# The entry of two single-head attention layers: input transposes and group moments ahead of the weights' norms

## The chip, the cores and the metric

One core of a Trainium2 chip runs the whole program: four attention layers in one launch. The metric is the device time of one execution in microseconds (us). TensorE (PE in the profile, PEld for its weight loads), VectorE (DVE), ScalarE (ACT), GpSimd (POOL) and the DMA queue of SyncE (SP) each run their own instruction list, and meet in semaphores.

## The reference, cut to what matters

The input is 4 batches of 48 x 48 = 2304 tokens with 128 channels. Two multi-head layers (8 heads of 16 channels) come first and two single-head layers after them. The change lies in the entry of the single-head layers, each of which computes, for each batch:

```python
xg = inputs.reshape(B, H, W, GROUPS, C // GROUPS)          # GROUPS = 32, so 4 channels a group
mean = jnp.mean(xg, axis=(1, 2, 4), keepdims=True)
var = jnp.var(xg, axis=(1, 2, 4), keepdims=True)
xn = ((xg - mean) * jax.lax.rsqrt(var + EPS)).reshape(B, H, W, C)
x = xn * gamma + beta
q = jnp.einsum('bhwc,cd->bhwd', x, wq) + bq                # and k, v in the same way
attn = jax.nn.softmax(jnp.einsum('bic,bjc->bij', q, k) * scale, axis=-1)
out = jnp.einsum('bij,bjc->bic', attn, v).reshape(B, H, W, C)
proj = jnp.einsum('bhwc,cd->bhwd', out, wo) + bo
return proj + inputs
```

## The kernel before, in words

The input X stays in SBUF (128 partitions x 72 tiles of 128 channels) from the first layer to the last; each layer updates it in place. `multi_head_layers` is one block of instruction lists, `single_head_layers` the next; a barrier of all engines lies between two blocks. So when the single-head block starts, X is complete in SBUF, while the weights of its two layers are not: SP loads them in 20 DMAs (lines 1025 to 1029).

A round is one batch of one layer; there are 8. In each round the 2304 tokens are prepared in 6 chunks of 384, and then attended in 6 chunks of 384 queries. The preparation of a round runs between the attention steps of the round before (table `PREPARE`); that of the first round has nothing to run between and stands by itself, in the order of `ORDER`:

- X, 6 chunks: TensorE transposes three tiles into a PSUM bank (line 1335), ScalarE copies them to `xt` (1098), VectorE takes the statistics of each channel (1163).
- M and G: VectorE joins the statistics to a mean and a variance (1167). A matmul with a matrix of group averages gives the group mean (1339), VectorE forms the second moment about it (1173), a second matmul averages that over the group (1342). GpSimd builds the matrix of averages at the block's start (1035 to 1042; semaphore `cset`).
- VectorE then finds the inverse root by four Newton steps on one column (`group_scale`, 1179 to 1193; the last instruction multiplies by gamma) and normalises `xt` to `ht` in three thirds of 768 tokens (`normalised`, 1201 and 1203).
- K and Q, 6 chunks each: a matmul of weights and `ht` (1345), ScalarE scales it and adds a bias (1104), and GpSimd splits the result into two float16 parts (1064 and 1066). There are four buffers between ScalarE and GpSimd, so chunk n waits for the split of chunk n - 4.
- V, 6 chunks: matmuls (1349), and VectorE adds the bias (1208).

Then come scores (1295), maxima (1133) and exponentials (1080) of the first queries.

Ahead of all this stand the scales. Keys and queries are scaled by powers of two which balance their sizes, found from the squared norms of the weights: GpSimd squares the weights after all 20 loads have landed (1047, 1048; semaphore `squares_set`), TensorE sums the squares in eight small matmuls (1355) into PSUM bank `Tb` 0, and VectorE works out exponents, scales and biases in nine small instructions (1239 to 1255; `scaled`, then `scales_set`). TensorE starts with the norms, VectorE with the chain of scales, ScalarE waits for `scales_set` ahead of everything.

GpSimd's order in the block is: matrix of averages, wait for the weights, squares, then for each round the output bias added to the whole batch of X, in one instruction (1055, which waits until the round's transposes are done), and the 12 splits.

The two `Tb` banks are used in turn. `TURNS` lists their users in order, beginning with the norms; a user waits (`bank_free`) until the one two places ahead has been emptied. For the second chunk of X that one is the norms, and the wait is for `scaled`.

Of the kernel before, what the change touches and what calls it, by code (L numbers as in the profile page):

```python
# [830 lines left out]
def single_head_layers(nc, X, ident, ins, L, NB):  # L831

    T = L // P
    NQC = L // QC
# [6 lines left out]
    LAYERS = len(LAYER_WEIGHTS)  # L841
    N_WEIGHT_DMAS = sum(len(w[k]) for w in LAYER_WEIGHTS for k in w)
    SCALE = C ** -0.5
    KW = [BANK] * (L // BANK) + ([L % BANK] if L % BANK else [])
    NK = len(KW)
# [8 lines left out]
    with ctx:  # L854
# [9 lines left out]
        w_square = sb("w_square", [P, LAYERS, 2, C], F32)  # L864
        c_square = sb("c_square", [P, LAYERS, 4], F32)
        norm2 = sb("norm2", [P, LAYERS, 2], F32)
# [34 lines left out]
        S = ctx.enter_context(nc.psum_tensor("S2", [P, 5, BANK], F32))  # L901
        Tb = ctx.enter_context(nc.psum_tensor("Tb", [P, 2, BANK], F32))
        O = ctx.enter_context(nc.psum_tensor("O2", [P, BANK], F32))

        wl = sem("wl")
        cset = sem("cset")
        squares_set = sem("squares_set")
        norms_ready = sem("norms_ready")
        scale_chain = sem("scale_chain")
        scaled = sem("scaled")  # L910
# [79 lines left out]
            return kq_ready, lb * len(KQ) + KQ.index((kind, c)) + 1  # L990


        TURNS = [("norms",)] + [(0, kind, c) for kind, c in ORDER]
        for g in range(CHUNKS):
            for kt in range(T):
                TURNS.append((g, "T", kt))
# [10 lines left out]
        def bank_free(*turn):  # L1007

            before = TURNS[turn_no[turn] - 2]
            if before[0] == "norms":  # L1010
                return scaled, 1
            if before[1] == "T":
                return moved(before[0], before[2])
            if before[1] == "Y":
                return x_done, before[0] + 1
            return emptied(*before)
# [57 lines left out]
        @block.scalar  # L1074
        def _(act):
            def exp_tile(g, t):
                act.wait_ge(max_ready, g * QT + t + 1)
                if g >= 3:
                    act.wait_ge(x_done, g - 2)
                nc.scalar.activation(pr[:, g % 2, t, :], S[:].rearrange("p k n -> p (k n)")[:, 0:L], ACT.Exp,  # L1080
                                     bias=nmx[:], scale=UNLIFT, accum_out=den[:, g % 3, t:t + 1]).then_inc(pr_ready, 1)

            def move(g, kt):
                act.wait_ge(prT_ps, g * T + kt + 1)
                if g * T + kt >= RING:
                    act.wait_ge(pv, g * T + kt - RING + 1)
                nc.scalar.copy(prT[:, kt % RING, :], bank(g, "T", kt)[:, 0:QC]).then_inc(moved_act, 1)  # L1087

            def outputs(g):
                act.wait_ge(pv, (g + 1) * T)  # L1090
                if g:
                    act.wait_ge(y_ps, g)
                nc.scalar.copy(oT[:], O[:, 0:QC]).then_inc(oT_ready, 1)

            def prepare(lb, kind, c):
                if kind == "X":
                    act.wait_ge(xt_ps, lb * NQC + c + 1)
                    nc.scalar.copy(xt[:, c * QC:(c + 1) * QC], bank(lb, "X", c)[:, 0:QC]).then_inc(xt_ready, 1)
                if kind in "KQ":
                    n, layer, which = lb * len(KQ) + KQ.index((kind, c)), lb // NB, "QK".index(kind)  # L1100
                    act.wait_ge(kq_ps, n + 1)
                    if n >= WHOLES:
                        act.wait_ge(low, n - WHOLES + 1)
                    nc.scalar.activation(whole[:, n % WHOLES, :], bank(lb, kind, c)[:, 0:QC], ACT.Identity,
                                         bias=qk_bias[:, layer, which:which + 1],
                                         scale=qk_scale[:, layer, which:which + 1]).then_inc(kq_ready, 1)

            act.wait_ge(scales_set, 1)
            for kind, c in ORDER:
                prepare(0, kind, c)  # L1110
            for t in range(QT):
                exp_tile(0, t)
            for g in range(CHUNKS):
                for kt in range(T):
                    if kt == 0 and g:
                        outputs(g - 1)
                    if kt in ACT_MOVES:
                        move(g, kt)
                    if prepared(g, kt):
                        prepare(g // NQC + 1, *prepared(g, kt))  # L1120
                    if kt % PARTS == 0 and g + 1 < CHUNKS:
                        exp_tile(g + 1, kt // PARTS)
            outputs(CHUNKS - 1)
# [3 lines left out]
        def _(dve):  # L1127
# [33 lines left out]
            def channel_stats(lb, c):  # L1161
                dve.wait_ge(xt_ready, lb * NQC + c + 1)
                nc.vector.bn_stats(st[:, c, :], xt[:, c * QC:(c + 1) * QC]).then_inc(stats_in, 1)

            def channel_mean(lb):
                dve.wait_ge(stats_in, (lb + 1) * NQC)
                nc.vector.bn_aggr(mv[:], st[:]).then_inc(mean_in, 1)
                dve.wait_ge(mean_in, lb + 1)
                dve.wait_ge(mean_ps, lb + 1)
                nc.vector.tensor_copy(gmean[:], bank(lb, "M", 0)[:, 0:1])  # L1170
                nc.vector.tensor_tensor(dev[:], mv[:, 0:1], bank(lb, "M", 0)[:, 0:1], ALU.subtract).then_inc(mean_taken, 1)
                dve.wait_ge(mean_taken, lb + 1)
                nc.vector.scalar_tensor_tensor(second[:], dev[:], dev[:], mv[:, 1:2], ALU.mult, ALU.add).then_inc(second_in, 1)
# [38 lines left out]
            def behind(lb, c, part):  # L1212
# [18 lines left out]
                for kt in range(part * PARTS, (part + 1) * PARTS):  # L1231
                    if kt in PREPARE[c] and PREPARE[c][kt][0] == "V":
                        values(lb, PREPARE[c][kt][1])

            dve.wait_ge(norms_ready, 1)
            dve.wait_ge(squares_set, LAYERS + 1)
            nc.vector.tensor_tensor(norm2[:], Tb[:, 0, 0:2 * LAYERS].rearrange("p (l k) -> p l k", k=2), c_square[:, :, 2:4],
                                    ALU.add).then_inc(scale_chain, 1)  # L1240
            dve.wait_ge(scale_chain, 1)
            nc.vector.tensor_scalar(expo2[:], norm2[:].bitcast(I32), 23, None, ALU.logical_shift_right).then_inc(scale_chain, 1)
# [10 lines left out]
            nc.vector.tensor_scalar(qk_scale[:, :, 1], bits2[:, :, 1].bitcast(F32), LIFT, None, ALU.mult).then_inc(scaled, 1)  # L1253
            dve.wait_ge(scaled, 1)
            nc.vector.tensor_tensor(qk_bias[:], qk_scale[:], c_all[:, :, 2:4], ALU.mult).then_inc(scales_set, 1)
            for c in range(NQC):
                channel_stats(0, c)
            channel_mean(0)
            group_scale(0)
            for third in range(3):  # L1260
                normalised(0, third)
            for c in range(NQC):
                values(0, c)
# [15 lines left out]

        @block.tensor  # L1280
        def _(pe):
            pe.wait_ge(cset, 3)
            pe.wait_ge(squares_set, LAYERS + 1)

            def scores(g, t):
                lb, c = divmod(g, NQC)
                n = g * QT + t
# [37 lines left out]

            def prepare(lb, kind, c):
                layer, b = divmod(lb, NB)
                if (lb, kind, c) != (0, "X", 0):
                    pe.wait_ge(*bank_free(lb, kind, c))
                into = bank(lb, kind, c)  # L1330
                if kind == "X":
                    if layer:
                        pe.wait_ge(x_done, (lb - NB + 1) * NQC)
                    for t in range(QT):
                        mm = nc.tensor.transpose(into[:, t * P:(t + 1) * P], X[:, b * T + c * QT + t, :], ident[:])  # L1335
                    mm.then_inc(xt_ps, 1)
                if kind == "M":
                    pe.wait_ge(mean_in, lb + 1)
                    nc.tensor.matmul(into[:, 0:1], group_avg[:], mv[:, 0:1], start=True, stop=True).then_inc(mean_ps, 1)
                if kind == "G":  # L1340
                    pe.wait_ge(second_in, lb + 1)
                    nc.tensor.matmul(into[:, 0:1], group_avg[:], second[:], start=True, stop=True).then_inc(second_ps, 1)
                if kind in "KQ":
                    pe.wait_ge(ht_ready, lb * 3 + (c * QC + QC - 1) // THIRD + 1)
                    nc.tensor.matmul(into[:, 0:QC], w_all[:, layer, "QK".index(kind), :], ht[:, c * QC:(c + 1) * QC],  # L1345
                                     start=True, stop=True).then_inc(kq_ps, 1)
                if kind == "V":
                    for t in range(QT):
                        mm = nc.tensor.matmul(into[:, t * C:(t + 1) * C], ht[:, c * QC + t * P:c * QC + (t + 1) * P],  # L1349
                                              w_all[:, layer, 2, :], start=True, stop=True)  # L1350
                    mm.then_inc(v_ps, 1)

            for layer in range(LAYERS):
                for m in range(2):
                    mm = nc.tensor.matmul(Tb[:, 0, 2 * layer + m:2 * layer + m + 1], w_square[:, layer, m, :],
                                          c_square[:, layer, 0:1], start=True, stop=True)
            mm.then_inc(norms_ready, 1)
            for kind, c in ORDER:
                prepare(0, kind, c)
            for t in range(QT):  # L1360
                scores(0, t)
# [66 lines left out]
```

## Time and profile before

| what | us |
|---|---|
| median of 3 runs | 5101.62 |
| lowest and highest of them | 5100.43, 5101.71 |
| the profiled execution's own time | 5103.61 |
| its span in the trace | 5101.9 |
| start of the single-head block's first load | 3567.94 |

The times of rows and views are counted from the start of the span. The profiled execution has a time of its own, which differs a little from the median of the runs; the span is the part of it that the trace covers. Where a view names a releaser, it is the last semaphore for which the instruction waited.

### The profile page before, as it was taken

To read this page: it belongs to the slowest core of one execution; us is meant where nothing else is said; L and a number is where in the kernel's file an instruction comes from. 1 tells how busy PE (TensorE), PEld (TensorE's weight loads), DVE (VectorE), ACT (ScalarE), POOL (GpSimd) and SP (SyncE) were. 2 spreads that over 40 slices of the span, in tenths; PEclk is the share of its full clock that TensorE was granted. 3 is DMA by queue.
4 is the path that set the end of the run, shared out by engine and by line. 5 is a ranking of instruction groups with operands and counts; after the bars stand their busy time and mean duration, and the time that the engine had idled before them with its cause. 6 is when DMAs were issued, how large, how long until landed. Compare 5 with 4: busy or idle time off the path is not lost. (4 is left out here: it accounts for less than half of the span.)

```text
span 5101.9 us, 93250 instructions
## 1 busy us (share of the span) xinstructions
PE 4862.5 (95%) x36192; PEld 2002.9 (39%) x36192; DVE 3967.4 (78%) x5506; ACT 3499.9 (69%) x5402; POOL 733.6 (14%) x1256
## 2 busy tenths in 40 slices
PE   4999999999999999999999999998799999999998
PEld 2233233333323323332332333322466666666665
DVE  3988988998998898899889889995455555555554
ACT  1888888888888888888888888887344444444443
POOL 3011012111111111211111111001211011001000
PEclk7999999999999999999999999999899999999999
DMA  3001001000100100010010010000000000000001
GB/s 70 2 8 22 2 2 22 9 1 14 17 1 2 28 3 1 15 15 1 8 22 2 1 23 8 2 2 3 5 1 1 1 1 1 1 1 1 1 1 38
DMA packets 49176, 45.79 MB, mean 9 GB/s; under 512 B 13410, under 2 KB 43364, under 8 KB 48740
## 3 DMA queue, kind: packets, MB, share of 16 engines
q1 hardware_dynamic: 48740, 39.83, 4.6%
q8 instruction: 292, 4.78, 0.4%
q14 instruction: 144, 1.18, 0.1%
HBM read 6.17 MB, written 4.72 MB: 2 GB/s over the span
## 5 line engine op out<-in xcount | busy, mean ns | idle before, releaser
L470 ACT ACTIVATE probs<-S 128x768 f32<-128x768 f32 x3456 | 2708.4, 813 | 594.4 <-PE S L719 564.2
L555 DVE TENSOR_REDUCE max_part<-M 128x2 f32<-128x1024 f32 (+1 forms) x1728 | 2111.7, 1222 | 343.6 <-PE M L674 328.4
L729 PE MATMUL O<-probs,v 128*32 128x384 f32 x13824 | 1475.4, 499 | 0.6 <-ACT probs L470 0.5
L674 PE MATMUL M<-ks,qs 48*128 48x512 f16 (+1 forms) x5760 | 1339.4, 364 | 46.4 <-DVE max_part L555 26.9
L566 DVE TENSOR_REDUCE max_part<-M 128x1 f32<-128x512 f32 (+1 forms) x1728 | 1171.6, 678 | 0.0
L719 PE MATMUL S<-qs,ks 50*128 50x384 f16 x6912 | 931.6, 325 | 17.5 <-ACT probs L470 4.1
L1133 DVE TENSOR_REDUCE mxp<-S 128x2 f32<-128x1024 f32 (+1 forms) x432 | 400.4, 955 | 444.2 <-PE S L1295 433.9
L1314 PE MATMUL O<-prT,va 128*128 128x384 f32 x1728 | 685.7, 487 | 0.0
L674 PEld LDWEIGHTS M<-ks,qs 48*128 48x128 f16 x5760 | 346.3, 93 | 819.1 <-DVE max_part L555 493.5
L1087 ACT COPY prT<-Tb 128x384 f32<-128x384 f32 x432 | 206.3, 478 | 604.3 <-PE Tb L1303 604.0
L719 PEld LDWEIGHTS S<-qs,ks 50*128 50x128 f16 x6912 | 345.9, 94 | 421.9 <-ACT probs L470 355.8
L729 PEld LDWEIGHTS O<-probs,v 128*32 128x32 f32 x13824 | 272.0, 108 | 560.0 <-issue 558.8
L1295 PE MATMUL S<-kT,qT 128*128 128x512 f16 (+1 forms) x2160 | 449.4, 361 | 12.1 <-ACT pr L1080 12.1
L1303 PE MATMUL Tb<-ident,pr 128*128 128x128 f32 x2592 | 421.6, 275 | 16.8 <-ACT prT L1087 11.7
L1303 PEld LDWEIGHTS Tb<-ident,pr 128*128 128x128 f32 x2592 | 322.5, 141 | 240.6 <-issue 102.7
L1080 ACT ACTIVATE pr<-S,nmx 128x2304 f32<-128x2304 f32 x144 | 314.2, 2182 | 140.9 <-DVE nmx L1139 140.9
L1295 PEld LDWEIGHTS S<-kT,qT 128*128 128x128 f16 x2160 | 212.5, 98 | 272.8 <-issue 47.6
L1145 DVE COPY prT<-Tb 128x384 f32<-128x384 f32 x432 | 236.6, 557 | 77.2 <-PE Tb L1303 76.6
L1314 PEld LDWEIGHTS O<-prT,va 128*128 128x128 f32 x1728 | 275.1, 191 | 47.7
L372 POOL TENSOR_TENSOR den_wide<-den_inv,zeros 128x384 f32<-128x384 f32 x96 | 79.7, 830 | 1259.2 <-DVE den_inv L577 1259.2
L378 POOL TENSOR_TENSOR o_norm<-o_sb,stage 128x384 f32<-128x384 f32 x96 | 95.5, 995 | 350.6 <-ACT stage L511 350.6
L784 PE MATMUL S<-xT,wqkv 128*128 128x128 f32 x576 | 108.4, 303 | 23.1 <-issue 20.9
(130 smaller groups left out, 2295.6 us busy)
## 6 DMA issues: line engine op xcount, KB each, us to landing
ks<-k_part SPq DMA_DIRECT2D x192, 72.0 KB, 2.6
qs<-q_part SPq DMA_DIRECT2D x192, 72.0 KB, 2.8
qs<-neg_rows SPq DMA_DIRECT2D x384, 1.5 KB
out_dram<-X SPq DMA_DIRECT2D x4, 1152.0 KB, 10.2
wqkv<-in_L_conv_Wqkv_dram SPq DMA_DIRECT2D x1, 192.0 KB
wqkv<-in_L_conv_w_qkv_dram SPq DMA_DIRECT2D x1, 192.0 KB
wo<-in_L_conv_Wo_dram SPq DMA_DIRECT2D x8, 8.0 KB
wo<-in_L_conv_w_out_dram SPq DMA_DIRECT2D x8, 8.0 KB
```

What stands on the lines that cost most here:

```text
L470: nc.scalar.activation(probs[:, kt % 2, 2 * hp:2 * hp + 2, :], S[:, 2 * hp:2 * hp + 2, 0:QC], ACT.Exp, scale=UNLIFT).then_inc(exp_done, 1)
L555: nc.vector.tensor_reduce(out, of, axis=AX.X, op=ALU.max).then_inc(a_done, 1)
L566: nc.vector.tensor_reduce(out, of, axis=AX.X, op=ALU.max).then_inc(b_done, 1)
L674: yield nc.tensor.matmul(M[:, bank, w * keys:(w + 1) * keys], qs[rows, r % 2, g, qc, pair, t * P:(t + 1) * P], ks[rows, r % 2, 2 * g + pai ...
L719: mm = nc.tensor.matmul(S[:, 2 * hp + e, 0:QC], ks[rows, r % 2, 2 * g + hp, kt * P:(kt + 1) * P], qs[rows, r % 2, g, qc, hp, :], start=Tru ...
L729: mm = nc.tensor.matmul(O[j * HCOL:(j + 1) * HCOL, 0:QC], v[:, r % 2, kt, g * HG + j, :], probs[:, kt % 2, j, :], start=(kt == 0), stop=(k ...
L1080: nc.scalar.activation(pr[:, g % 2, t, :], S[:].rearrange("p k n -> p (k n)")[:, 0:L], ACT.Exp, bias=nmx[:], scale=UNLIFT, accum_out=den[: ...
L1133: nc.vector.tensor_reduce(mxp[:, first:first + banks], of, axis=AX.X, op=ALU.max).then_inc(max_taken, 1)
L1145: nc.vector.tensor_copy(prT[:, kt % RING, :], bank(g, "T", kt)[:, 0:QC]).then_inc(moved_dve, 1)
L1295: mm = nc.tensor.matmul(S[:, k, 0:KW[k]], qT[:, lb % 2, qp, queries], kT[:, lb % 2, kp, keys], start=(m == 0), stop=(m == 2))
L1303: mm = nc.tensor.transpose(bank(g, "T", kt)[:, t * P:(t + 1) * P], pr[:, g % 2, t, kt * P:(kt + 1) * P], ident[:])
L1314: nc.tensor.matmul(O[:, 0:QC], va[:, lb % 2, kt, :], prT[:, kt % RING, :], start=(kt == 0), stop=(kt == T - 1)).then_inc(pv, 1)
```

## The change

`TURNS` no longer begins with the norms. The norms' eight matmuls become a function that TensorE calls ahead of the first K chunk, and they write into the last bank of the scores, `S[:, NK - 1]`. TensorE waits for `cset` only ahead of the group mean's matmul, and for `squares_set` only ahead of the norms; the first two chunks of X wait for no bank. ScalarE waits for `scales_set` ahead of the first K chunk. VectorE starts with the statistics and the group mean, waits there for all weight loads, does the group scale and the first third of the normalising, then the chain of scales, and after it the second and third third.

```diff
--- before.py
+++ after.py
@@ -990,7 +990,7 @@
             return kq_ready, lb * len(KQ) + KQ.index((kind, c)) + 1
 
 
-        TURNS = [("norms",)] + [(0, kind, c) for kind, c in ORDER]
+        TURNS = [(0, kind, c) for kind, c in ORDER]
         for g in range(CHUNKS):
             for kt in range(T):
                 TURNS.append((g, "T", kt))
@@ -1007,8 +1007,6 @@
         def bank_free(*turn):
 
             before = TURNS[turn_no[turn] - 2]
-            if before[0] == "norms":
-                return scaled, 1
             if before[1] == "T":
                 return moved(before[0], before[2])
             if before[1] == "Y":
@@ -1105,8 +1103,9 @@
                                          bias=qk_bias[:, layer, which:which + 1],
                                          scale=qk_scale[:, layer, which:which + 1]).then_inc(kq_ready, 1)
 
-            act.wait_ge(scales_set, 1)
             for kind, c in ORDER:
+                if (kind, c) == KQ[0]:
+                    act.wait_ge(scales_set, 1)
                 prepare(0, kind, c)
             for t in range(QT):
                 exp_tile(0, t)
@@ -1232,11 +1231,17 @@
                     if kt in PREPARE[c] and PREPARE[c][kt][0] == "V":
                         values(lb, PREPARE[c][kt][1])
 
+            for c in range(NQC):
+                channel_stats(0, c)
+            channel_mean(0)
+            dve.wait_ge(wl, 16 * N_WEIGHT_DMAS)
+            group_scale(0)
+            normalised(0, 0)
 
 
             dve.wait_ge(norms_ready, 1)
             dve.wait_ge(squares_set, LAYERS + 1)
-            nc.vector.tensor_tensor(norm2[:], Tb[:, 0, 0:2 * LAYERS].rearrange("p (l k) -> p l k", k=2), c_square[:, :, 2:4],
+            nc.vector.tensor_tensor(norm2[:], S[:, NK - 1, 0:2 * LAYERS].rearrange("p (l k) -> p l k", k=2), c_square[:, :, 2:4],
                                     ALU.add).then_inc(scale_chain, 1)
             dve.wait_ge(scale_chain, 1)
             nc.vector.tensor_scalar(expo2[:], norm2[:].bitcast(I32), 23, None, ALU.logical_shift_right).then_inc(scale_chain, 1)
@@ -1253,11 +1258,7 @@
             nc.vector.tensor_scalar(qk_scale[:, :, 1], bits2[:, :, 1].bitcast(F32), LIFT, None, ALU.mult).then_inc(scaled, 1)
             dve.wait_ge(scaled, 1)
             nc.vector.tensor_tensor(qk_bias[:], qk_scale[:], c_all[:, :, 2:4], ALU.mult).then_inc(scales_set, 1)
-            for c in range(NQC):
-                channel_stats(0, c)
-            channel_mean(0)
-            group_scale(0)
-            for third in range(3):
+            for third in range(1, 3):
                 normalised(0, third)
             for c in range(NQC):
                 values(0, c)
@@ -1279,9 +1280,6 @@
 
         @block.tensor
         def _(pe):
-            pe.wait_ge(cset, 3)
-            pe.wait_ge(squares_set, LAYERS + 1)
-
             def scores(g, t):
                 lb, c = divmod(g, NQC)
                 n = g * QT + t
@@ -1325,7 +1323,7 @@
 
             def prepare(lb, kind, c):
                 layer, b = divmod(lb, NB)
-                if (lb, kind, c) != (0, "X", 0):
+                if turn_no[lb, kind, c] >= 2:
                     pe.wait_ge(*bank_free(lb, kind, c))
                 into = bank(lb, kind, c)
                 if kind == "X":
@@ -1335,6 +1333,7 @@
                         mm = nc.tensor.transpose(into[:, t * P:(t + 1) * P], X[:, b * T + c * QT + t, :], ident[:])
                     mm.then_inc(xt_ps, 1)
                 if kind == "M":
+                    pe.wait_ge(cset, 3)
                     pe.wait_ge(mean_in, lb + 1)
                     nc.tensor.matmul(into[:, 0:1], group_avg[:], mv[:, 0:1], start=True, stop=True).then_inc(mean_ps, 1)
                 if kind == "G":
@@ -1350,12 +1349,18 @@
                                               w_all[:, layer, 2, :], start=True, stop=True)
                     mm.then_inc(v_ps, 1)
 
-            for layer in range(LAYERS):
-                for m in range(2):
-                    mm = nc.tensor.matmul(Tb[:, 0, 2 * layer + m:2 * layer + m + 1], w_square[:, layer, m, :],
-                                          c_square[:, layer, 0:1], start=True, stop=True)
-            mm.then_inc(norms_ready, 1)
+            def norms():
+
+                pe.wait_ge(squares_set, LAYERS + 1)
+                for layer in range(LAYERS):
+                    for m in range(2):
+                        mm = nc.tensor.matmul(S[:, NK - 1, 2 * layer + m:2 * layer + m + 1], w_square[:, layer, m, :],
+                                              c_square[:, layer, 0:1], start=True, stop=True)
+                mm.then_inc(norms_ready, 1)
+
             for kind, c in ORDER:
+                if (kind, c) == KQ[0]:
+                    norms()
                 prepare(0, kind, c)
             for t in range(QT):
                 scores(0, t)
```

## Rows read from the trace of the kernel before

**Rows 1.** The page's busy times: engine, busy us (share of the span), instructions.
```profile
PE 4862.5 (95%) x36192; PEld 2002.9 (39%) x36192; DVE 3967.4 (78%) x5506; ACT 3499.9 (69%) x5402; POOL 733.6 (14%) x1256
```

**Rows 2.** The chain of waits, 3540 to 3650 us: start, length, what.
```profile
3577.31 2.92 DMA r_all<-in_L_conv_bp_dram
...
3580.30 1.18 POOL w_square L1047 x2
...
3585.16 3.84 PE Tb L1335 x15
...
3591.30 2.82 DVE second L1173
...
3601.31 0.68 ACT whole L1104
...
3602.04 0.51 POOL kT L1064
...
3602.62 0.91 POOL kT L1066
...
3612.69 0.92 POOL qT L1066
...
3614.42 4.11 PE Tb L1349 x30
```

**Rows 3.** Busy times by stretch: the ten us ahead of the landing.
```profile
core 0: us, PE busy (x) PEld busy (x) DVE busy (x) ACT busy (x) POOL busy (x), PEclk, DMA share, GB/s
...
3570.00:3580.00 10.00, 0.00 (x0) 0.00 (x0) 0.00 (x0) 0.00 (x0) 0.00 (x0) 0.50 0.29 66
3580.00:3590.00 10.00, 6.40 (x26) 4.72 (x26) 4.68 (x15) 2.87 (x6) 2.28 (x4) 0.56 0.00 0
```

**Rows 4.** Timeline: start, length, engine, line, operation, [idle before it and its releaser].
```profile
3567.94 0.35 SPq L1025 DMA_DIRECT2D w_all<-in_L_conv_wq_dram  x1
...
3581.44 0.20 POOL L1048 TENSOR_TENSOR c_square<-c_all 128x8 f32<-128x8 f32 x1
...
3583.48 0.88 PE L1335 MATMUL Tb<-ident,X 128*128 128x128 f32 x3
3583.66 0.16 DVE L1239 TENSOR_TENSOR norm<-Tb,c_square 128x4 f32<-128x4 f32 x1 [25.27 <-PE Tb L1355]
...
3585.33 0.48 ACT L1098 COPY xt<-Tb 128x384 f32<-128x384 f32 x1 [18.87 <-DVE qk_bias L1255]
...
3589.02 0.48 ACT L1098 COPY xt<-Tb 128x384 f32<-128x384 f32 x1 [0.26 <-PE Tb L1335]
3589.06 5.04 POOL L1055 TENSOR_TENSOR X<-X,r_all 128x2304 f32<-128x2304 f32 x1 [7.42 <-PE Tb L1335]
3589.53 0.56 DVE L1163 BATCH_NORM_STATS2 st<-xt 128x6 f32<-128x384 f32 x1 [0.18 <-ACT xt L1098]
...
3594.86 0.16 DVE L1179 TENSOR_SCALAR gvar<-Tb 128x1 f32<-128x1 f32 x1 [0.74 <-PE Tb L1342]
...
3595.42 0.22 DVE L1186 SCALAR_TENSOR_TENSOR newton_a<-root,gvar 128x1 f32<-128x1 f32 x1
...
3596.06 0.22 DVE L1186 SCALAR_TENSOR_TENSOR newton_a<-root,gvar 128x1 f32<-128x1 f32 x1
...
3598.17 0.68 DVE L1201 TENSOR_SCALAR ht<-xt,gmean,gscale 128x768 f32<-128x768 f32 x1
3598.88 0.62 DVE L1203 TENSOR_SCALAR ht<-ht,c_all 128x768 f32<-128x768 f32 x1
```

**Rows 5.** The second moment's line: count, ns min/median/max, first and last start.
```profile
L1173 DVE SCALAR_TENSOR_TENSOR second<-dev,mv x8: 219/220/2812, 3591.3 to 4788.5; 128x1 f32<-128x1 f32 x8
```

**Rows 6.** The same view of a Newton line of the multi-head layers.
```profile
L605 DVE SCALAR_TENSOR_TENSOR root_b<-root_a,var_eps x12: 162/482/498, 1459.7 to 2778.8; 128x18 f32<-128x18 f32 x12
```

**Rows 7.** The same view of the line that ends each third's normalising.
```profile
L1203 DVE TENSOR_SCALAR ht<-ht,c_all x24: 619/620/621, 3598.9 to 4825.6; 128x768 f32<-128x768 f32 x24
```

**Rows 8.** Timeline of the first three score sets of the single-head layers.
```profile
3618.37 3.08 PE L1295 MATMUL S<-kT,qT 128*128 128x512 f16 x15
...
3625.55 4.76 PE L1295 MATMUL S<-kT,qT 128*128 128x512 f16 x15 [4.10 <-ACT pr L1080]
...
3634.41 5.84 PE L1295 MATMUL S<-kT,qT 128*128 128x512 f16 x15 [4.09 <-ACT pr L1080]
```

## The prediction

> **What bounds the kernel now.** First the page's busy times: TensorE is busy for 95% of the span [rows 1], so over the whole kernel it is the limit, and nothing in this change takes work from it. The change touches one seam, the entry of the single-head layers, so I read the chain of waits there. It runs on no compute engine at first: the last of 20 small weight loads is issued at 3577.31 us and has landed at 3580.23 [rows 2]. From there it goes one step at a time: squares of the weights on GpSimd, norms on TensorE, the chain of scales on VectorE, the transposes of the input, moments, group scale, normalised input, keys, and then GpSimd's splitting of keys and queries from 3602.04 on [rows 2]. The splitting goes at 1.44 us a chunk ((3612.69 - 3602.62)/7) and hands over to the value matmuls at 3614.42 [rows 2]; what comes before its start therefore moves the end one for one. In the ten us ahead of the landing no compute engine is busy at all, and the granted clock is at half [rows 3]. The input does not come from those loads: it lies in SBUF since the block before. So the transposes and moments can stand beside the loads, and the question is what then comes last between 3580.23 and the first split, 21.81 us now.
>
> **Step 1: transposes and moments ahead of the landing.** The block's first loads are issued at 3567.94 [rows 4]; I let TensorE start there. A chunk of three transposes takes 0.88 us, and the six copies behind them start 0.74 us apart ((3589.02 - 3585.33)/5) [rows 4], at a clock that is at half for most of that stretch, as it will be in the new place [rows 3]. The last copy would start at 3567.94 + 0.88 + 0.03 + 5 x 0.74 = 3572.55. From that copy to the second moment is 2.28 us (to 3591.30 [rows 2]), the second moment itself takes 0.22 when nothing holds it [rows 5], and from its end (3594.12) to the group variance is 0.74 [rows 2, 4]: 3575.79. That leaves 4.4 us of cover under the loads; if it went, each us over it would count. What the step takes off the path: the transposes, the statistics, and the long second moment.
>
> **Step 2: the group scale behind the landing.** VectorE waits for all weights because the scale needs gamma; queued behind that wait is nothing that could run earlier except the normalising itself. Group scale to normalising is 3598.17 - 3594.86 = 3.31 us [rows 4], so undisturbed it would be ready at 3580.30 + 3.31 = 3583.6. I don't believe in undisturbed. GpSimd is released at the same moment: squares until 3581.64, and behind them the bias added to the input, 5.04 us [rows 4], which now need not wait for transposes and so starts at about 3581.68 and ends at 3586.72. In the kernel before, the second moment stood beside that very instruction and took 2.81 us where the other seven took 0.22 [rows 5]; it ended at 3594.12, 0.02 behind GpSimd's 3589.06 + 5.04 = 3594.10 [rows 2, 4]. A similar form in the multi-head layers takes 0.16 or nearly 0.5 [rows 6]. Both read two tensors from SBUF. The statistics with one input ran beside the same GpSimd instruction at their usual length (0.56) [rows 4]. Each of the four Newton steps has two such two-input instructions, and the last product is a ninth. I let the first one pass between the squares and the second be held till 3586.74. From the second step's start to normalising is 3598.17 - 3596.06 = 2.11 [rows 4], so with 0.02 between, normalising starts at 3588.87. Ends: 3583.6 if nothing is held, 3589.27 if the very first is held (from its end before, 3595.42 + 0.22, to 3598.17 is 2.53). I take 3588.87, because the nearest row is the same GpSimd instruction. Gain so far 3598.17 - 3588.87 = 9.30 us.
>
> **Step 3: the norms.** Their eight matmuls stand before the first keys and need only the squares, done by 3581.64 and several us ahead of the normalised input: free on TensorE. The bank of the scores is not written until after the values, so it costs nothing; the shift of all later turns by one bank changes no distance. The chain of scales runs on VectorE behind the first third: 3585.33 - 3583.66 = 1.67 us to ScalarE's release [rows 4]. The first third takes 3598.88 + 0.62 - 3598.17 = 1.33, so the scales are there 3.00 us after its start; the first key chunk was taken up by ScalarE 3.14 after it (3601.31) [rows 2, 4]. So 0.14 to spare, and the first split starts as before 3602.04 - 3598.17 = 3.87 after the normalising.
>
> **Step 4: the other two thirds.** Before, they were over when GpSimd began to split; now they start 3.00 after the first third's start, and GpSimd's splitting at 3.87. No row shows these instructions beside a GpSimd instruction: 24 of them took 0.619 to 0.621 [rows 7]. Bounds: nothing, if they pass like the statistics; or the rest of four instructions goes into the splitting's chain: the first pair ends at 3.00 + 0.68 + 0.03 + 0.62 = 4.33, 0.46 past 3.87, then 0.68 + 0.62: 1.76 us, whichever side goes first each time. The statistics take 0.56 for 384 elements while these take 0.62 for 768 [rows 4, 7]; they seem to fetch twice as wide, so I place them with the two-input rows that were held, and take 1.76.
>
> By the Trainium skill, "SBUF — State Buffer", section "Who interferes with whom", a VectorE scalar operation in a mode that uses both port pairs and a GpSimd instruction shut each other out, the later one for the whole length of the earlier. No run here shows that form yet; by the rule the sum has the 1.76, by the statistics' row alone it has 0.
>
> **Sum.** 9.30 - 1.76 = 7.54 us. The profiled execution took 5103.61 us, of which 5101.9 are span; it would take 5096.1. It was 2.0 above the median of the runs shown, 5101.62, from which the same subtraction gives 5094.1: the forecast. The first score sets move the result by some us in either direction: 15 matmuls took 3.08, 4.76 and 5.84 us [rows 8] depending on the clock. Own range: 5091.5 to 5097.
>
> **Rivals.**
> 1. The thirds pass beside the splitting: 9.30 gained, 5092.3. For it: the row of the statistics. Against: their pace.
> 2. The group scale is not held either: normalising at 3583.6, splitting at 3587.5, just behind the bias (3586.72): 14.6 gained, 5087.0. Against it are rows 5 and 6; it decides if two-input instructions get between GpSimd's reads.
> 3. The last third starves: GpSimd's splits are back to back, and if they keep the way, the last third waits until they run out of chunks after four. Then they stand for 1.30 (the third) + 2.54 (from a third's end, 3599.50, to a split at 3602.04) = 3.84: 9.30 - 0.46 - 3.84 = 5.0 gained, 5096.6 [rows 2, 4].
> 4. Slower: TensorE, busy early and then idle again, stays at half clock from the first keys through the first scores. Values (4.11) and the first set (3.08) double: 7.2 us [rows 2, 8]; the second set goes from 4.76 to 6.16, 1.4 more: 8.6 against 7.54 gained, 5102.7. It decides if the clock is still at half when the values begin. Against: twelve key and query chunks come first, as before.
> 5. The change doesn't do what it says: the moments are not there before the landing, because the engines start late in the block. Beyond the 4.4 of cover each us counts, and with some 13 us lost nothing is left: 5101.6. Against: nothing but the transposes stands first in TensorE's order.
>
> **How the numbers follow.** Forecast 0.50, rival 1 0.22, rival 2 0.08, rival 3 0.10, rival 4 0.05, rival 5 0.05. The range 5088.5 to 5098 holds the forecast, rivals 1 and 3 with the clock's play, and leaves out rivals 2, 4 and 5. 0.2%, about what a measurement of this kernel can tell from no change, is 10.2 us: below 5091.4 lie rival 2, about a third of rival 1 and a tenth of the forecast, 0.08 + 0.07 + 0.05, with something for unpriced gains 0.24. Above 5111.8 only a case worse than rival 4: 0.03. The rest is 0.73.
>
> **What would show it.** Step 1: transposes from about 3568 and the group matmuls done by 3576. Step 2: one Newton instruction of several us that ends with GpSimd's bias, normalising 8 to 9 us after the landing. Step 3: ScalarE's first keys released by TensorE, not by the scales. Step 4: instructions of the second and third third longer than 0.68, or splits longer than 0.51 and 0.91 or further apart than 1.44. I am wrong if the Newton steps run at 0.64 throughout, or if the first split comes later than 3596.

## The result and the profile after

The changed kernel took 5093.86 us, median of 20 runs (5092.5 to 5096.4), beside 5101.57 for the kernel before (20 runs, 5100.43 to 5103.81): 7.71 us less. The ratio is 0.9985, 95% interval 0.9978 to 0.9992. The forecast was 5094.1.

The chain of waits of the changed kernel (start, length, what); [rows 2] is the same view of before:

```profile
3575.48 2.91 DMA r_all<-in_L_conv_bp_dram
...
3579.88 4.94 DVE root L1190
...
3590.88 0.57 POOL kT L1062
...
3602.12 0.92 POOL qT L1064
...
3603.85 4.11 PE Tb L1348 x30
```

The last load has landed at 3575.48 + 2.91 = 3578.39. From there the chain no longer goes through squares, norms, scales and transposes, but through the group scale, and 4.94 us of it are one product of a single column. Since the profiled executions enter the block at different times, distances from the landing (3580.23 before, 3578.39 after) compare them:

| us after the landing | before | forecast | after |
|---|---|---|---|
| normalising starts | 17.94 | 8.64 | 8.56 |
| first split starts | 21.81 | 12.51 | 12.49 |
| eighth split's second half starts | 32.46 | 24.92 | 23.73 |
| values' main run starts | 34.19 | 26.65 | 25.46 |
| first transposes of attention | 68.13 | 60.59 | 60.57 |

The column "forecast" is before, less the 9.30 of the prediction, and from the eighth split on less its 7.54. The timeline of the changed kernel shows how each comes about:

```profile
3566.05 4.46 PE L1333 MATMUL Tb<-ident,X 128*128 128x128 f32 x18 [1.81 <-PEq L140]
...
3573.20 0.35 PE L1341 MATMUL Tb<-second,group_avg 128*128 128x1 f32 x2 [0.73 <-DVE second L1172]
...
3578.41 0.16 DVE L1178 TENSOR_SCALAR gvar<-Tb 128x1 f32<-128x1 f32 x1 [5.36 <-DMA r_all<-in_L_conv_bp_dram]
...
3579.76 5.03 POOL L1053 TENSOR_TENSOR X<-X,r_all 128x2304 f32<-128x2304 f32 x1
...
3579.86 1.86 PE L1357 MATMUL S<-c_square,w_square 128*128 128x1 f32 x8 [6.31 <-POOL c_square L1046]
3579.88 4.93 DVE L1190 TENSOR_TENSOR root<-root,newton_b 128x1 f32<-128x1 f32 x1
...
3586.95 0.68 DVE L1200 TENSOR_SCALAR ht<-xt,gmean,gscale 128x768 f32<-128x768 f32 x1
...
3589.67 0.17 DVE L1260 TENSOR_TENSOR qk_bias<-qk_scale,c_all 128x4 f32<-128x4 f32 x1
...
3590.15 0.67 ACT L1102 ACTIVATE whole<-Tb,qk_bias,qk_scale 128x384 f32<-128x384 f32 x1 [19.12 <-PE Tb L1344]
3590.46 0.62 DVE L1202 TENSOR_SCALAR ht<-ht,c_all 128x768 f32<-128x768 f32 x1
3590.88 0.56 POOL L1062 CAST kT<-whole 128x384 f16<-128x384 f32 x1 [6.09 <-ACT whole L1102]
3591.00 0.86 DVE L1200 TENSOR_SCALAR ht<-xt,gmean,gscale 128x768 f32<-128x768 f32 x1
...
3591.52 1.10 POOL L1064 TENSOR_TENSOR kT<-whole,kT 128x384 f16<-128x384 f32 x1
3591.89 1.15 DVE L1202 TENSOR_SCALAR ht<-ht,c_all 128x768 f32<-128x768 f32 x1
...
3592.57 0.83 POOL L1062 CAST kT<-whole 128x384 f16<-128x384 f32 x1
...
3593.48 0.91 POOL L1064 TENSOR_TENSOR kT<-whole,kT 128x384 f16<-128x384 f32 x1
```

The transposes run from 3566.05, as the block's first load is issued (3566.01), and the second group matmul is over at 3573.55; VectorE's group variance waits until the loads have landed. GpSimd's bias runs from 3579.76 to 3584.79, and the product `root` from 3579.88 to 3584.81: 4.93 us for what takes 0.16 in the other 31 places. The norms' matmuls lie inside that wait. ScalarE's first keys are released by TensorE at 3590.15, after the last scale (3589.67 + 0.17). Then come the four instructions of the later thirds beside the splits.

Last, the first four score sets, after, and the fourth of before (the first three are in [rows 8]):

```profile
3607.79 3.08 PE L1293 MATMUL S<-kT,qT 128*128 128x512 f16 x15
...
3614.97 4.74 PE L1293 MATMUL S<-kT,qT 128*128 128x512 f16 x15 [4.10 <-ACT pr L1078]
...
3623.81 5.43 PE L1293 MATMUL S<-kT,qT 128*128 128x512 f16 x15 [4.10 <-ACT pr L1078]
...
3633.34 5.78 PE L1293 MATMUL S<-kT,qT 128*128 128x512 f16 x15 [4.10 <-ACT pr L1078]
...
3638.96 0.82 PE L1301 MATMUL Tb<-ident,pr 128*128 128x128 f32 x6
```

```profile
3644.11 4.42 PE L1295 MATMUL S<-kT,qT 128*128 128x512 f16 x15 [3.86 <-ACT pr L1080]
...
3648.36 0.82 PE L1303 MATMUL Tb<-ident,pr 128*128 128x128 f32 x6
```

Together the sets are 19.03 us in this execution and 18.10 before (3.08 + 4.76 + 5.84 + 4.42). Of the 8.73 us gained up to the values (34.19 - 25.46) 7.56 are left at the first transposes (68.13 - 60.57). The sets are 0.93 of the 1.17 lost; the other 0.24 is the wait ahead of the fourth set, 4.10 for 3.86.

### The profile page after: what moved, and what is told of

Its sections match the earlier page's. It is cut to its first block and busy times, and to the rows that moved or that the text cites. A ratio compares the mean times of both kernels' runs of the same rounds, so it can differ in the third digit from the quotient of the medians.

```text
span 5092.5 us, 93250 instructions
## 1 busy us (share of the span) xinstructions
PE 4862.0 (95%) x36192; PEld 2003.1 (39%) x36192; DVE 3969.8 (78%) x5506; ACT 3500.0 (69%) x5402; POOL 734.2 (14%) x1256
## 3 DMA queue, kind: packets, MB, share of 16 engines
q8 instruction: 292, 4.78, 0.4%
q14 instruction: 144, 1.18, 0.1%
```

## The experiments

**The theory.** The loads cover transposes and moments; the bias added to the input, released by the same landing, then holds the group scale for 4.8 us; thirds and splits collide for some 0.6 us; and the clock of the first score sets takes about 1 us of what is left. The rivals: the order matters and not the cover of the loads; the long product has another cause than the bias; the collision costs the 1.76 of the prediction; the sets' length has nothing to do with the clock.

### The cover of the loads

One wait goes back to the head of TensorE's list, so that the transposes start only after the loads and the squares of the weights:

```diff
         def _(pe):
+            pe.wait_ge(squares_set, LAYERS + 1)
+
             def scores(g, t):
```

> The changed kernel, but TensorE waits for the squares of the weights ahead of the first transposes: the order of the change without the cover of the loads. If the cover is the gain: transposes start 1.5 us after the landing, the last copy is 6.2 after it (8.8 in the kernel before), the second moment is held by the bias again, the first split comes 19.2 after the landing, and the time is 5101.6 - 2.0 = 5099.6. Rival, the gain is that norms and scales no longer stand ahead of the transposes, and the loads do not matter: it keeps most of the 7.7 us, 5095 or less.

Measured: 5100.96 us (11 runs) beside 5101.97 for the kernel before, run beside it, ratio 0.9996 (0.9987 to 1.0005): not to be told from before. Its timeline:

```profile
3580.56 1.19 POOL L1045 TENSOR_TENSOR w_square<-w_all 128x256 f32<-128x256 f32 x2 [10.99 <-DMA r_all<-in_L_conv_bp_dram]
...
3581.96 4.22 PE L1335 MATMUL Tb<-ident,X 128*128 128x128 f32 x18 [15.56 <-POOL c_square L1046]
...
3588.59 2.73 DVE L1172 SCALAR_TENSOR_TENSOR second<-dev,mv 128x1 f32<-128x1 f32 x1
...
3595.44 0.68 DVE L1200 TENSOR_SCALAR ht<-xt,gmean,gscale 128x768 f32<-128x768 f32 x1
...
3599.38 0.56 POOL L1062 CAST kT<-whole 128x384 f16<-128x384 f32 x1 [8.07 <-ACT whole L1102]
```

The last load lands at 3580.49 here (3577.56 + 2.93 in the chain of waits): normalising starts 14.95 after it and the first split 18.89; 19.2 was expected. The second moment is held again, for 2.73 us, until the bias ends. By the trace 2.92 us are gained up to the first split and 2.34 up to the first scores, which start 35.80 after the landing (3616.29) for 38.14 before. The score sets then take 18.93 us for 18.10, and 1.28 is left at the first transposes of attention (66.85 after the landing for 68.13). The runs show 1.0 where 2.0 was expected. So with the bias where it stands the new order alone is worth little: most of the gain is the cover of the loads. What the order would be worth with the bias elsewhere, no run shows.

### The bias in the way of the group scale

```diff
             for lb in range(ROUNDS):
-                add_bias(lb)
+                if lb:
+                    add_bias(lb)
                 for kind, c in KQ:
                     part(lb, kind, c)
+                if lb == 0:
+                    add_bias(lb)
```

> The bias added to the first batch goes behind the 12 splits on GpSimd's list. If the bias add is what holds the Newton steps: in the changed kernel one product takes 4.93 us where it takes 0.16 undisturbed, so normalising starts 4.77 us earlier, at 3.8 us after the landing of the weights, and the time is 5093.9 - 4.8 = 5089.1 us. One Newton instruction still waits some 0.5 us for the squares. Rival, another cause of that long product or something else that is late next (norms, scales, the splits themselves): the time stays within 1 us of 5093.9. Second rival, the bias add hurts more in its new place, beside the values and the first maxima: slower than 5093.9.

Measured: 5088.48 us (7 runs), ratio to before 0.9973 (0.9962 to 0.9983). Its timeline:

```profile
3576.75 0.16 DVE L1181 TENSOR_SCALAR gvar<-Tb 128x1 f32<-128x1 f32 x1 [5.07 <-DMA r_all<-in_L_conv_bp_dram]
...
3577.32 0.68 DVE L1188 SCALAR_TENSOR_TENSOR newton_a<-root,gvar 128x1 f32<-128x1 f32 x1
...
3578.22 0.16 DVE L1193 TENSOR_TENSOR root<-root,newton_b 128x1 f32<-128x1 f32 x1
...
3580.52 0.68 DVE L1203 TENSOR_SCALAR ht<-xt,gmean,gscale 128x768 f32<-128x768 f32 x1
```

The product takes 0.16 us, and normalising starts 3580.52 - 3576.75 = 3.77 us after the group variance where it took 3586.95 - 3578.41 = 8.54: 4.77 earlier, the number expected. One instruction still waits, 0.68 for 0.22, for the second of the squares. So it is the bias that holds the product. In its new place it runs from 3602.32 to 3607.36, and the first score set starts 24.64 after the landing (3601.36 - 3576.72) for 29.40 in the changed kernel: 4.76 earlier, so nothing was lost up to there.

### Thirds and splits

Twice, the collision was taken away: once with the thirds ahead of the scales, once with the later thirds on ScalarE.

```diff
             group_scale(0)
-            normalised(0, 0)
+            for third in range(3):
+                normalised(0, third)
...
-            for third in range(1, 3):
-                normalised(0, third)
```

> All three thirds of the normalising ahead of the chain of scales, so that no third stands beside a split. Scales are then there 5.5 us after the start of the normalising where the first keys wait for them from 3.1 on: 2.3 us lost. Back comes what the collision of thirds and splits cost. If that was 0.6 us (as the changed kernel's rows read, one split 0.52 late and one 0.06): 5093.9 + 1.7 = 5095.6. If it was the 1.76 of the prediction: 5094.4.

```diff
+                    nc.scalar.activation(offset[:], minus_mean[:], ACT.Identity, bias=c_all[:, 0, 1:2], scale=gscale[:]).then_inc(offset_set, 1)
...
+                        nc.scalar.activation(ht[:, col], xt[:, col], ACT.Identity, bias=offset[:], scale=gscale[:]).then_inc(act_thirds, 1)
...
-            for third in range(1, 3):
-                normalised(0, third)
```

> The second and third third of the first round's normalising on ScalarE, which is idle there, as one instruction each with scale and offset; VectorE's list is shorter by four instructions. No split should be longer than 0.51 and 0.92 us or start later than 1.44 after the one before. If the collision costs 0.6 us: 5093.3. If it costs 1.76: 5092.1. If ScalarE becomes the limit (offset and two thirds of about 1 us each end 2.4 after the scale, the first keys need it at 3.2): same or slower.

Measured: 5094.73 us (11 runs) and 5093.93 (11 runs), each with an interval of 4 to 5 us on either side: beside 5093.86 neither can be told from the changed kernel, nor 0.6 from 1.76. The traces can. The first splits with the thirds on ScalarE (first fence), and with the thirds ahead of the scales (second fence):

```profile
3592.22 0.67 ACT L1107 ACTIVATE whole<-Tb,qk_bias,qk_scale 128x384 f32<-128x384 f32 x1 [0.77 <-PE Tb L1363]
...
3592.95 0.50 POOL L1067 CAST kT<-whole 128x384 f16<-128x384 f32 x1 [6.09 <-ACT whole L1107]
...
3593.53 0.91 POOL L1069 TENSOR_TENSOR kT<-whole,kT 128x384 f16<-128x384 f32 x1
...
3594.39 0.50 POOL L1067 CAST kT<-whole 128x384 f16<-128x384 f32 x1
```

```profile
3591.62 1.23 ACT L1102 ACTIVATE whole<-Tb,qk_bias,qk_scale 128x384 f32<-128x384 f32 x2 [21.38 <-DVE qk_bias L1261]
...
3592.35 0.50 POOL L1062 CAST kT<-whole 128x384 f16<-128x384 f32 x1 [8.31 <-ACT whole L1102]
```

Without a third beside them the splits take 0.50 and 0.91 and follow 1.44 apart; in the changed kernel they took 0.56, 1.10 and 0.83, and the second one's second half started 1.96 after the first one's (3593.48 - 3591.52). From the first split to the second half of the eighth is 10.65 us before (3612.69 - 3602.04), and 11.24 after (3602.12 - 3590.88). The collision costs 0.59, not 1.76. With the thirds first, ScalarE's first keys wait for the scales: 2.2 us more to the first split (3592.35 is 14.71 after its landing, for 12.49), where 2.3 was expected.

### The clock of the first score sets

Behind each of the first three sets TensorE was given 16 more matmuls (`FILL` is 16), in both kernels. They write into the `Tb` banks, and so wait until VectorE has taken the values from these:

```diff
             for t in range(QT):
                 scores(0, t)
+                pe.wait_ge(va_ready, NQC)
+                for i in range(FILL):
+                    nc.tensor.matmul(Tb[:, i % 2, :], qT[:, 0, 0, 0:P], kT[:, 0, 0, 0:BANK], start=True, stop=True)
```

> The kernel before with 16 further matmuls of 128x512 behind each of the first three score sets, into a bank that nobody reads; TensorE is otherwise idle there for some 4.1 us each time. If the clock of those sets is what moved the result: the second to fourth set take 3.08 us as the first does (4.76, 5.84 and 4.42 in the profile of before), 5.8 us less, 5101.8 - 5.8 = 5096.0. Rival, the sets' length has another cause, or the added matmuls are in the sets' way: 5101.8 or more.

> The same 48 matmuls in the changed kernel (its sets took 4.74, 5.43 and 5.78 us: 6.7 to gain): 5093.9 - 6.7 = 5087.2. With both kernels filled the clock has no part in the difference. If the change is worth 8.7 us where the values begin and the clock then took 1 of it back, the filled kernels differ by 8.7; if the 7.7 of the runs is all there is, by 7.7.

Measured: 5095.87 us (11 runs, 5095.23 to 5098.1) and 5087.17 (8 runs, 5086.66 to 5087.97), beside 5101.07 for the kernel before, run beside them. The difference is 8.70, and the rows of the changed kernel give 8.73 up to the values. From the landing to the first transposes of attention the traces of the two filled kernels show 62.60 us (3640.61 - 3578.01) and 53.86 (3632.63 - 3578.77): 8.74. The timeline of the changed kernel with the added matmuls:

```profile
3608.19 3.08 PE L1294 MATMUL S<-kT,qT 128*128 128x512 f16 x15
...
3611.11 3.62 PE L1370 MATMUL Tb<-kT,qT 128*128 128x512 f16 x16
...
3615.36 3.08 PE L1294 MATMUL S<-kT,qT 128*128 128x512 f16 x15 [0.64 <-ACT pr L1079]
...
3622.54 3.08 PE L1294 MATMUL S<-kT,qT 128*128 128x512 f16 x15 [0.64 <-ACT pr L1079]
...
3629.72 3.08 PE L1294 MATMUL S<-kT,qT 128*128 128x512 f16 x15 [0.65 <-ACT pr L1079]
```

All four sets take 3.08 us, and the added work lies in time that was idle. Busy times and the granted clock of one stretch among the sets (columns as in [rows 3]), first of the changed kernel, then with the added matmuls:

```profile
3620.00:3630.00 10.00, 5.43 (x15) 1.95 (x15) 3.56 (x6) 2.27 (x2) 0.00 (x0) 0.66 0.01 2
```

```profile
3620.00:3630.00 10.00, 8.71 (x42) 3.85 (x41) 3.18 (x6) 4.54 (x4) 0.00 (x0) 1.00 0.00 0
```

Without them the clock is at half (1.2 for 2.4 GHz) for part of the stretch, mean 0.66, with them at full. So the waits for the exponentials, each some 4 us, are paid twice: as idle time and as a slower set behind.

With this blur taken out, the other experiments were run again beside one another:

> The changed kernel with the 48 added matmuls once more, as the base for the three beside it on the same chip: 5087.2 us, within 0.5.

> The bias behind the splits, and the 48 added matmuls. By the rows the values begin 4.77 us earlier (20.69 after the landing for 25.46). If the clock of the score sets is the only thing that blurs the times, this shows in full: 4.8 below the base, 5082.4. Rival, the bias has a cost in its new place that no view names: less than 4 below the base.

> All thirds ahead of the chain of scales, and the 48 added matmuls. By the rows 2.22 us later to the first split, 0.59 back from the collision: 1.6 above the base, 5088.8. If the collision were the 1.76 of the prediction: 0.5 above the base.

> Second and third third on ScalarE, and the 48 added matmuls. If the collision costs 0.6 us: 0.6 below the base, 5086.6. If it costs 1.76: 5085.4. If ScalarE's two instructions cost as much elsewhere: the base.

| filled kernel | median us | against the base | expected | ratio to before (interval) | landing to first transposes in the trace, us | against the base |
|---|---|---|---|---|---|---|
| changed kernel (base) | 5087.97 (7 runs) | | | 0.9972 (0.9961 to 0.9983) | 53.85 (3632.72 - 3578.87) | |
| bias behind the splits | 5083.56 (5 runs) | -4.41 | -4.8 | 0.9964 (0.9951 to 0.9976) | 49.07 (3627.41 - 3578.34) | -4.78 |
| thirds ahead of the scales | 5089.29 (8 runs) | +1.32 | +1.6 | 0.9974 (0.9964 to 0.9984) | 55.48 (3633.17 - 3577.69) | +1.63 |
| later thirds on ScalarE | 5087.23 (7 runs) | -0.74 | -0.6 | 0.9972 (0.9960 to 0.9983) | 53.28 (3631.80 - 3578.52) | -0.57 |

The base came out 0.8 above the 5087.2 expected; the kernel before was 1.3 higher beside it, too (5102.41 for 5101.07). The differences of the medians lie nearer to the 4.77 of the bias and the 0.6 of the collision than to 1.76, but the intervals to the kernel before are as wide as in the runs without added matmuls, so the medians alone do not decide it. The distances in the traces do: the three differences are within 0.03 us of the 4.77 of the bias, of 2.22 - 0.59 = 1.63, and of the 0.59 of the collision.

### Further along the same way

```diff
+            for m, name in enumerate(LAYER_WEIGHTS[0]["col"][:2]):
+                sp.dma_start(c_all[:, 0, m:m + 1], ins[name].rearrange("(p a) -> p a", a=1)).then_inc(norm_loaded, 16)
...
-            dve.wait_ge(wl, 16 * N_WEIGHT_DMAS)
+            dve.wait_ge(norm_loaded, 32)
             group_scale(0)
-            normalised(0, 0)
+            for third in range(3):
+                normalised(0, third)
...
-            for third in range(1, 3):
-                normalised(0, third)
```

with the bias behind the splits as above; GpSimd waits for the two early loads, too, ahead of its squares.

> The first layer's gamma and beta are loaded first, with a semaphore of their own, and VectorE waits for these two loads alone; the bias goes behind the splits; the group scale and all three thirds come ahead of the chain of scales. If the landing of the other weights then sets the pace: squares 1.4, norms 1.9, scales 1.7 us, first split about 5.9 us after the landing where it is 12.5 in the changed kernel, and no third beside a split (0.6): 5093.9 - 7.2 = 5086.7; against the version with the bias behind the splits (7.7 us) some 2.4 less. Rival, thirds or Newton steps are late next, as they meet the squares: 5088 or more.

> The version with gamma apart, and the 48 added matmuls. If both effects add: 5086.7 - 6 = 5080 to 5081. If they overlap, as one shortens what the other hides: 5084 or more.

Measured: 5087.31 us (7 runs), and with the added matmuls 5081.0 (5 runs, 5080.91 to 5082.77), ratio to before 0.9961 (0.9949 to 0.9974): the fastest here, 20 us below before. The effects of order and clock add. The version without the added matmuls fell short: 13.76 below the kernel before that ran beside it, where the bias alone had given 13.49 (5101.97 - 5088.48). Its timeline:

```profile
3578.45 1.50 POOL L1050 TENSOR_TENSOR w_square<-w_all 128x256 f32<-128x256 f32 x2 [11.31 <-DMA r_all<-in_L_conv_bp_dram]
3578.55 0.92 DVE L1210 TENSOR_SCALAR ht<-ht,c_all 128x768 f32<-128x768 f32 x1
...
3579.91 0.51 POOL L1051 TENSOR_TENSOR c_square<-c_all 128x8 f32<-128x8 f32 x1
...
3584.05 0.67 ACT L1110 ACTIVATE whole<-Tb,qk_bias,qk_scale 128x384 f32<-128x384 f32 x1 [13.65 <-DVE qk_bias L1269]
...
3584.79 0.50 POOL L1067 CAST kT<-whole 128x384 f16<-128x384 f32 x1 [4.37 <-ACT whole L1110]
```

The rival has a part in this: thirds and squares meet, squares take 1.50 for 1.18 and the small one 0.51 for 0.20, so the first split is 6.4 us after the landing instead of 5.9. The score sets were 19.23 us long together in this execution (3.08 + 5.69 + 5.92 + 4.54); with them at full clock the version stands 20.07 below the kernel before beside it, and the bias alone 18.85 (5102.41 - 5083.56), so 1.2 us of the 2.4 expected came. The trace of that version (with the added matmuls) shows where the rest went:

```profile
3578.03 1.90 POOL L1051 TENSOR_TENSOR w_square<-w_all 128x256 f32<-128x256 f32 x2 [11.37 <-DMA r_all<-in_L_conv_bp_dram]
...
3584.78 0.50 POOL L1068 CAST kT<-whole 128x384 f16<-128x384 f32 x1 [4.37 <-ACT whole L1111]
```

The squares take 1.90 there, the first split comes 6.89 after the landing (3577.89), 1.0 later than expected, and from the landing to the first transposes of attention it is 47.66 us, 1.41 less than the 49.07 with the bias alone.

## Why the prediction was right, and where it was not

- **What bounds the entry: right.** The landing opens the chain in both traces.
- **Step 1: right.** Moments were to be there 7.85 us after the block's first load and 4.4 ahead of the landing; it was 7.54 (3573.55 - 3566.01) and 4.8. That the cover is the gain was shown by taking it away.
- **Step 2: right, in mechanism and size.** The gain at the normalising was to be 9.30 and was 9.38. The second two-input instruction was held until the bias ended, as put; the first one was not let pass freely but waited 0.46 us for a square. The seven short second moments beside the one long one [rows 5], and the GpSimd instruction that ended with it, were enough to foresee the wait of another instruction. Rival 2, nothing held, is out.
- **Step 3: right.** TensorE and not the scales released the first keys: 3.20 us after the start of normalising, for 3.14.
- **Step 4: the right mechanism, the wrong size.** This is the term of the sum that failed: 1.76 was taken, 0.59 measured. I had added the whole of each instruction on one side to the other side's chain. When GpSimd's three instructions began (3590.88, 3591.52 and 3592.57), the third beside each had 0.20, 0.34 and 0.47 us to go (to 3591.08, 3591.86 and 3593.04): 1.01 in all, where the prediction had 0.46, 0.68 and 0.62. The first of these is timing, as the pair ended 4.13 after the start of normalising and not 4.33, and the splits began at 3.93 and not 3.87. The other two are short because a held third ended 0.42 us after the split that held it, where it takes 0.67 or 0.62 alone. And GpSimd lost less than each third had to go, by 0.14 or 0.15 each time: 0.06 + 0.19 + 0.33 = 0.58. VectorE's two held thirds lost 0.19 + 0.53 = 0.72, and that cost nothing: behind them the splits follow 1.44 apart ((3602.12 - 3593.48)/6). GpSimd's lengths are rough, but their sum agrees with the 0.59 between starts. Rival 1 (no collision) and rival 3 (the third starves) are out as well. The Trainium skill, "SBUF — State Buffer", section "Who interferes with whom", says that of a VectorE scalar operation in a two-port mode and a GpSimd instruction the one issued first keeps the shared ports for its whole length, and the other blocks. The trace agrees that the two hold each other; it does not agree that the later instruction stands for the whole length of the earlier, where the cast lost 0.06 to a third that still had 0.20 to go. The same section says that a VectorE instruction with two SBUF inputs contends with a GpSimd instruction that reads SBUF. For the product and the bias the trace agrees with it (4.93 us, ended 0.02 behind).
- **The sum: right by two errors that cancel.** Up to the values it was 8.73 and not 7.54. About 1 us was then lost at the first score sets, whose clock the prediction had as an uncertainty of either sign and not as a cost: 8.70 with the sets at full clock, 7.71 in the runs. That the number came out within 0.2 us of the forecast is luck. Why the changed kernel loses more there than the one before, on average over the runs, stays open: its four sets took 19.03 us in this trace, but those of its variants without added matmuls between 16.89 (thirds ahead of the scales) and 19.46 (thirds on ScalarE), and no run shifts only the time at which the sets begin.
- **Rival 4 and rival 5: out.** The granted clock was 1.00 from 3603.85 to 3610.90, through the values and the first set (3.08), and the engines did start with the block.
- **The bound of 0.2% and the range:** 7.71 us is 0.15% and stays inside the bound, to which the prediction gave a chance of 0.73; the interval of the ratio does not reach 1. The prediction names two ranges, 5091.5 to 5097 and 5088.5 to 5098; the median lies in both.

## What to carry to other kernels

When a stage waits for a load, sort its first work by what needs the load, put the rest in front, and then look at what else the same landing releases: a long GpSimd instruction that nobody needs soon can stand before one column of VectorE, here for 4.8 us. Price a collision of two engines by what each loses when they stand side by side, not by whole lengths. Where a forced idle time of TensorE lies ahead of its next work, look at the clock of that work: here full clock in the sets was worth 5.20 us to the kernel before (5101.07 - 5095.87) and 6.69 to the changed one (5093.86 - 5087.17), nearly as much as the change itself. Distances from one landing in the traces then tell a change's worth sooner than the medians of the runs.

## What the runs showed of the hardware

- A product of two single columns on VectorE, 0.16 us alone, stood 4.93 us beside one GpSimd instruction that reads two tensors from SBUF, and ended 0.02 us after it.
- Scalar operations over 768 columns (0.62 and 0.67 us alone) and GpSimd's splits (0.50 and 0.91) slow one another, but by less than their whole lengths: GpSimd lost 0.58 us in all and VectorE 0.72. A held third ended 0.42 us after the split that held it, and a held split 0.36 (for 0.50) or 0.76 (for 0.91) after the third.
- 48 matmuls whose results nobody reads, 3.62 us in each of three idle times, took the kernel before from 5101.07 to 5095.87 us (ratio 0.9991, interval 0.9982 to 1.0, which just reaches no change), and brought all sets to 3.08 us.
